# Attention and expert kernel: another order of the first two pairs' normalisation, routing and weight splits

### What does this kernel compute?

```python
x = x + wkv(w, u, layernorm(x), ctx)      # scan over 64 positions
h = layernorm(x)
probs = softmax(h @ gate_w)               # 256 -> 32
weight, sel = top_k(probs, 8)
weight = weight / sum(weight)             # tokens past an expert's capacity are dropped
y = down[e]( silu(h @ w_gate[e]) * (h @ w_up[e]) )
x = x + sum over chosen e of weight * y
```

### Which lines change?

The order of instructions on four engines is changed. On ScalarE the norm of the first pair stands ahead of the high split of slot 1's first part; its high part of h stands between the logarithm and the exponential of the second pair's inverse; slot 1's last high split moves into the first step. On TensorE the first pair's logits begin with a matmul of zeros over both tiles, then all terms with the high part of h, and the terms with the low part come last, behind the wait for it; the other units' logits have their low terms last, too. The transposes of the second pair's mixed values move behind the first transposes of W (the routing weights), and two `keep_clock` calls are shorter (13 and 3 matmuls for 14 and 5). On VectorE the two parts of `refine` are apart, and the addition of the second pair's mixed values moves behind the first step. On GpSimd one low split moves ahead of the first pair's power and one into the second step.

```diff
--- before.py
+++ after.py
@@ -409,11 +409,11 @@
                 power(u, u.first_norm)
             pool.wait_ge(gate_hi_ready, 1)
             pool.tensor_tensor(gate_lo[:], gate_sb[:], gate_hi[:].bitcast(F32), ALU.subtract).then_inc(gate_ready, 1)
-            split_low(0, 0, 0)
+            for part in range(2):
+                split_low(0, part, 0)
             power(first, first.second_norm)
-            for part in range(1, 3):
-                split_low(0, part, 0)
-            for part in range(3):
+            split_low(0, 2, 0)
+            for part in range(2):
                 split_low(1, part, 1)
 
             def product_low(n, k, p):
@@ -440,7 +440,7 @@
 
             third = later(2)
             turn(0, 0, PASSES, {(0, 0): [lambda: power(second, second.second_norm)],
-                                (0, 1): [lambda: power(third, third.first_norm)]}, split=(2,))
+                                (0, 1): [lambda: split_low(1, 2, 1), lambda: power(third, third.first_norm)]}, split=(2,))
             def tiles_beside(it, k):
                 at, back, _, front = cycle(it, k)
                 if at == 0:
@@ -516,10 +516,13 @@
             def norm_h(u):
                 norm_apply(u, x1, h_normed, u.second_norm)
 
-            def invert(u):
+            def begin_invert(u):
 
                 act.wait_ge(den_ready, u.n + 1)
                 chain.link(nc.scalar.activation(inv[u.slot][:], den_ps[u.slot], ACT.Ln))
+
+            def end_invert(u):
+
                 nc.scalar.activation(inv[u.slot][:], inv[u.slot][:], ACT.Exp, scale=-1.0).then_inc(inv_ready, 1)
 
             def spread_experts():
@@ -579,19 +582,20 @@
             exps(first)
             norm_x(second)
             exps(second)
-            invert(first)
+            begin_invert(first)
+            end_invert(first)
             act.wait_ge(gate_landed, 16)
             nc.scalar.activation(gate_hi[:], gate_sb[:], ACT.Copy).then_inc(gate_hi_ready, 1)
             for part in range(3):
                 split_high(0, part, 0)
             decay_factors(1, factors[1])
+            norm_h(first)
+            begin_invert(second)
+            take_h(first)
+            end_invert(second)
             split_high(1, 0, 1)
-            norm_h(first)
-            invert(second)
-            take_h(first)
-            for part in range(1, 3):
-                split_high(1, part, 1)
             route_exps(first_routed)
+            split_high(1, 1, 1)
 
             def step(n, k, p, between=(), tiles=None):
 
@@ -616,7 +620,8 @@
                             split_high(ahead % 2, k % GT, pair_before(half, it) * 2 + ahead, steps_of_last_user(half, it, ahead))
 
             third = later(2)
-            turn(0, 0, PASSES, {(0, 2): [lambda: norm_h(second), lambda: widen(first_routed)],
+            turn(0, 0, PASSES, {(0, 0): [lambda: split_high(1, 2, 1)],
+                                (0, 2): [lambda: norm_h(second), lambda: widen(first_routed)],
                                 (0, 3): [lambda: take_h(second), lambda: norm_x(third)],
                                 (0, 4): [lambda: route_exps(second_routed), lambda: exps(third), lambda: fetch_silu(0)],
                                 (1, 0): [lambda: widen(second_routed)],
@@ -701,17 +706,31 @@
                 if u is first_routed:
                     pe.wait_ge(gate_ready, 1)
                 pe.wait_ge(h_hi_ready, u.n + 1)
+
+                def operands(t):
+                    if u.slot == 2:
+                        return tile_hi[:], tile_lo[:]
+                    cols = slice((u.tile + t) * P, (u.tile + t + 1) * P)
+                    return h_hi[:, :, cols], h_lo[:, :, cols]
+
+                to = logits_ps[u.slot]
+                if u is first_routed:
+
+                    nc.tensor.matmul(to, zeros_bf[:, 0:P], zeros_bf[:, 0:u.tiles * E], start=True, stop=False)
+                    for t in range(u.tiles):
+                        hi, _ = operands(t)
+                        for g, k in ((g, k) for k in range(KT) for g in (gate_hi, gate_lo)):
+                            nc.tensor.matmul(to[:, t * E:(t + 1) * E], hi[:, k, :], g[:, k, :], start=False, stop=False)
                 pe.wait_ge(h_lo_ready, u.n + 1)
                 for t in range(u.tiles):
-                    if u.slot < 2:
-                        cols = slice((u.tile + t) * P, (u.tile + t + 1) * P)
-                        hi, lo = h_hi[:, :, cols], h_lo[:, :, cols]
-                    else:
-                        hi, lo = tile_hi[:], tile_lo[:]
-                    terms = [(a, b, k) for k in range(KT) for a, b in ((hi, gate_hi), (hi, gate_lo), (lo, gate_hi))]
+                    hi, lo = operands(t)
+                    terms = [(lo, gate_hi, k) for k in range(KT)]
+                    if u is not first_routed:
+                        terms = [(hi, g, k) for k in range(KT) for g in (gate_hi, gate_lo)] + terms
                     for n, (a, b, k) in enumerate(terms):
-                        last = nc.tensor.matmul(logits_ps[u.slot][:, t * E:(t + 1) * E], a[:, k, :], b[:, k, :],
-                                                start=(n == 0), stop=(n == len(terms) - 1))
+                        last = nc.tensor.matmul(to[:, t * E:(t + 1) * E], a[:, k, :], b[:, k, :],
+                                                start=(n == 0 and u is not first_routed),
+                                                stop=(n == len(terms) - 1 and (u is not first_routed or t == u.tiles - 1)))
                 last.then_inc(logits_ready, 1)
 
             def first_counts():
@@ -875,17 +894,17 @@
             pe.wait_ge(inv_ready, 1)
             keep_clock(3)
             turn_mixed(first)
-            keep_clock(14)
+            keep_clock(13)
             turn_h(first)
-            keep_clock(5)
+            keep_clock(3)
             logits(first_routed)
             project(0, 0, 0, 0, 0, 0, 0)
             project(0, 0, 0, 1, 0, 0, 0)
-            turn_mixed(second)
             project(1, 0, 0, 0, 0, 1, 0)
 
             third = later(2)
-            turn(0, 0, PASSES, {(0, 3): [lambda: logits(second_routed), lambda: turn_kv(third)],
+            turn(0, 0, PASSES, {(0, 0): [lambda: turn_mixed(second)],
+                                (0, 3): [lambda: logits(second_routed), lambda: turn_kv(third)],
                                 (1, 0): [first_counts],
                                 (1, 1): [lambda: turn_parts(first_routed)],
                                 (1, 3): [lambda: turn_parts(second_routed)],
@@ -1045,11 +1064,15 @@
                 all_fractions(u)
                 end_sums(u)
 
-            def refine(u):
+            def begin_refine(u):
 
                 s = u.slot
                 dve.wait_ge(inv_ready, u.n + 1)
                 link(nc.vector.tensor_tensor(den_ps[s], den_ps[s], inv[s][:], ALU.mult))
+
+            def end_refine(u):
+
+                s = u.slot
                 link(nc.vector.scalar_tensor_tensor(out=inv[s][:], in0=den_ps[s], scalar=2.0, in1=inv[s][:],
                                                     op0=ALU.subtract, op1=ALU.mult))
 
@@ -1158,7 +1181,8 @@
             sums_done = sums(first)
             fractions(first, *sums_done)
             weighed = begin_sums(second)
-            refine(first)
+            begin_refine(first)
+            end_refine(first)
             mix(first)
             q_done = scan_keys(second)
             add_mixed(first)
@@ -1166,11 +1190,11 @@
             p_done = scan_values(second, weighed)
             fractions(second, q_done, p_done)
             h_low(first)
-            refine(second)
+            begin_refine(second)
             largest(first_routed)
+            end_refine(second)
+            choose(first_routed)
             mix(second)
-            choose(first_routed)
-            add_mixed(second)
 
             def step(n, k, p, spreads):
 
@@ -1210,7 +1234,7 @@
                 add_output(0, q)
 
             third = later(2)
-            turn(0, 0, PASSES, {(0, 0): [(stats_h, second), (keep_chosen, first_routed)],
+            turn(0, 0, PASSES, {(0, 0): [(add_mixed, second), (stats_h, second), (keep_chosen, first_routed)],
                                 (0, 1): [(stats_x, third)],
                                 (0, 2): [(h_low, second)],
                                 (0, 3): [(largest, second_routed)],
```

### Where does the old version spend its time?

The page is one execution under the profiler, slowest core; times in us unless marked ns, Lnnn a source line. Parts: engine busy times, 40 slices in busy tenths (PEclk is TensorE's granted clock), DMA queues, the critical chain, the costliest instruction groups (busy, mean ns, idle before and its releaser), DMA issues.

```text
span 255.5 us, 4342 instructions
## 1 busy us (share of the span) xinstructions
PE 240.2 (94%) x1412; PEld 201.9 (79%) x1415; DVE 137.7 (54%) x353; ACT 131.8 (52%) x246; POOL 151.6 (59%) x141
## 2 busy tenths in 40 slices
PE   5658899999999999999999999999999999999993
PEld 2423889997887887888888788888888888888883
DVE  4596865983759827972886563242424242424243
ACT  2785568554695469359654713253535353535410
POOL 5136851349758694779476232376867686868630
PEclk9999999999999999999999999999999999999998
DMA  6940561000512505060504100002323242600002
GB/s 187 288 134 35 152 181 61 3 1 4 144 41 60 148 14 172 4 183 22 163 24 132 57 0 0 0 3 66 121 68 121 59 126 50 203 17 3 0 0 82
DMA packets 38413, 19.96 MB, mean 78 GB/s; under 512 B 29944, under 2 KB 38392, under 8 KB 38392
## 3 DMA queue, kind: packets, MB, share of 16 engines
q1 hardware_dynamic: 37544, 19.27, 26.1%
q10 hardware_dynamic: 848, 0.43, 0.6%
HBM read 18.65 MB, written 1.05 MB: 77 GB/s over the span
## 4 chain that ended last, share of the span: by engine, by line
PE 78%; SPq 6%; DVE 5%; ACT 3%; POOL 3%; DMA 2%; issue 2%; DVEq 0%; POOLq 0%; ACTq 0%
PE bank L759 47%; PE bank L799 25%; SPq L334 3%; DMA raw<-in_L_ffn_w_down_dram 2%; SPq L331 2%; PE bank L713 2%; POOL wlo L393 1%; DVE t_sb L1187 1%; PE bank L780 1%; POOL t_lo L424 1%; DVE t_sb L1181 1%; PE bank L694 1%; ACT t_hi L608 1%; ACT normed L508 1%; PE bank L670 1%
## 5 line engine op out<-in xcount | busy, mean ns | idle before, releaser
L424 POOL TENSOR_TENSOR t_lo<-t_sb,t_hi 128x512 fp32r<-128x512 f32 (+1 forms) x53 | 61.9, 1168 | 77.1 <-ACT t_hi L608 77.1
L759 PE MATMUL bank<-h_hi,whi 128*128 128x512 f32 (+1 forms) x216 | 84.5, 391 | 0.9 <-DVE t_sb L1187 0.4
L759 PE MATMUL bank<-h_hi,wlo 128*128 128x512 f32 (+1 forms) x216 | 79.8, 370 | 0.0
L759 PE MATMUL bank<-h_lo,whi 128*128 128x512 f32 (+1 forms) x216 | 79.7, 369 | 0.0
L393 POOL TENSOR_TENSOR wlo<-raw,whi 128x768 fp32r<-128x768 f32 x42 | 77.2, 1843 | 3.9 <-ACT whi L573 3.5
L608 ACT ACTIVATE t_hi<-t_sb 128x512 fp32r<-128x512 f32 (+1 forms) x54 | 31.4, 581 | 85.1 <-DVE t_sb L1187 85.0
L1181 DVE TENSOR_TENSOR t_sb<-bank,s_sb 128x512 f32<-128x512 f32 (+1 forms) x54 | 34.0, 629 | 72.8 <-ACT s_sb L601 36.1
L799 PE MATMUL bank<-whi,t_hi 128*128 128x256 f32 x192 | 49.7, 291 | 0.1
L799 PE MATMUL bank<-wlo,t_hi 128*128 128x256 f32 x192 | 48.1, 282 | 0.0
L759 PEld LDWEIGHTS bank<-h_hi,wlo 128*128 128x128 f32 x216 | 40.6, 188 | 7.7
L759 PEld LDWEIGHTS bank<-h_hi,whi 128*128 128x128 f32 x216 | 41.0, 190 | 6.4 <-DVE t_sb L1187 1.2
(11 more groups left out here) (123 smaller groups left out, 192.6 us busy)
## 6 DMA issues: line engine op xcount, KB each, us to landing
raw<-in_L_ffn_w_gate_dram SPq DMA_DIRECT2D x14, 384.0 KB
raw<-in_L_ffn_w_up_dram SPq DMA_DIRECT2D x14, 384.0 KB
raw<-in_L_ffn_w_down_dram SPq DMA_DIRECT2D x42, 128.0 KB
out_dram<-x SPq DMA_DIRECT2D x4, 256.0 KB, 2.5
x_sb<-in_x_dram SPq DMA_DIRECT2D x1, 512.0 KB, 7.0
ctx_tile<-in_ctx_dram SPq DMA_DIRECT2D x4, 128.0 KB, 5.8
x_sb<-in_x_dram SPq DMA_DIRECT2D x1, 256.0 KB, 3.6
ctx_sb<-in_ctx_dram SPq DMA_DIRECT2D x1, 256.0 KB, 5.0
```

The source lines that it names most:

```text
L424: pool.tensor_tensor(t_lo[k % 2][:, c], t_sb[:, c], t_hi[k % 2][:, c].bitcast(F32), ALU.subtract).then_inc(t_lo_ready, 1)
L759: last = nc.tensor.matmul(ps[:, c], up_weight(w, slot, part, k, j), h[:, k, tokens], start=(i == 0), stop=(i == len(terms) - 1))
```

### How long did it take before?

| | before |
|---|---|
| time, median of 3 runs | 257.98 us (257.68 to 261.2) |
| the profiled execution's own time | 257.4 us |
| its span in the profile | 255.5 us |
| TensorE busy | 240.2 us, 94% |
| VectorE, ScalarE, GpSimd busy | 137.7, 131.8, 151.6 us |
| mean granted TensorE clock | 0.997 |
| busy in the chain that ended last | TensorE 78% |

### Faster or slower?

New time over old: 0.9954, so close to no change.

The changed kernel took 256.93 us (median of 9 runs, 256.45 to 257.25), the kernel before 257.98 us (9 runs); the ratio is 0.9954, with a 95% interval of 0.9932 to 0.9976. So it is faster by 1.05 us, clear of the noise, and far within 2%.

The account below looks back on a forecast made before the run. From 22 to 35 us a chain of short operations over four engines feeding TensorE was taken as the bound; 1.0 + 0.9 = 1.9 us gained, less 0.7, left 1.2 to 1.3: likeliest 256.6 us, range 255.7 to 257.6.

Parts of the forecast that it names:

- The term for the norm and the high part: ScalarE before the first products: conversion (0.84 us) and exponential (0.63) out of the way, high part waiting for transposes: 1.0 us gained.
- The term for the logits: TensorE, first pair: eight of twelve logits matmuls, 0.11 us apart, run beside the low part's subtraction: 0.9 us gained.
- The term given back on VectorE: Second pair's addition (0.74 us) now stands between first and second product: 0.7 us of the 1.9 us lost.
- The low split moved into the loop: GpSimd: a low split of about 1.85 us delays the third step's low part, expected to be needed later still.
- The way to the other side, the clock: TensorE: shortened clock-keeping row lets granted clock fall by half over next 5 us of work: about 262 us; chance 0.03.

Follow-up runs that it names:

- the kernel with both low splits altered: Changed kernel with GpSimd's second low split back behind the first pair's power and slot 1's last low split behind the third step's low part: 256.75 us, ratio 0.9925.

### Why was the prediction right, and which of its terms were not?

The forecast was 256.6 us, from a sum that gave a gain of 1.2 to 1.3 us (off 257.98 that is 256.7 to 256.8; the forecast went 0.1 us further), within 2%. Measured were 256.93 us and a gain of 1.05 us, by the interval 0.6 to 1.8 us.

**The main cause.** In the kernel before, the first pair's norm on ScalarE stood behind a weight split, and that split could only begin when the transfer of a whole slot of weights had landed, at 21.93 us in its trace, by which GpSimd had the norm's scale all but ready (22.07). The norm began 0.63 us after its scale. The change puts the norm first, so the transfer is off the path. With the split put back ahead of the norm, and all else as changed, the kernel took 257.75 us, 1.0003 times the kernel before (0.9975 to 1.0030): the gain was gone. In that trace the norm began 0.80 us after its scale was ready. That place alone, put into the kernel before, made it 0.9975 times as long (0.9963 to 0.9988), so it gains by itself.

**The term for the norm and the high part, 1.0 us: the wait right, its cause not named.** The prediction saw that the norm waited for the split, and counted the split's own 0.84 us and part of the second pair's exponential, 0.63. The split's length is not what sets the loss: it ends 0.84 us after the weights land, whenever that is, and over eight traces they landed between 21.45 and 23.00 us. Measured from VectorE's addition ahead of it, the norm came 0.6 us earlier in five of the six traces that have it first (3.39 or 3.40 us for 4.00 before). In the trace of the changed kernel it gained nothing (3.98), because VectorE's negated mean was held up there. By each trace's own landing the place saves 0.15 to 1.52 us, about 1.0 in the middle; that is an estimate, by where the norm would have stood in the old order. Behind the norm the high part gained only 0.1 us (it began 2.00 us after the norm for 2.13 before), since it then waits for its transposes.

**The term for the logits, 0.9 us: right, a little large.** With all twelve matmuls behind the low part of h again, the largest logit came 0.70 us later after the high part, the second product too, and the kernel took 257.83 us, 1.0003 times the kernel before (0.9975 to 1.0032). So this order is as necessary to the net gain as the norm's place. From the norm to the first product the change gains 0.96 us, and with about 1.0 for the norm's place that makes gains of some 2 us (an estimate) against losses of 1.27, told next; without either gain nothing is left.

**The term given back on VectorE, 0.7 us: right, a little small.** The prediction said that the second pair's addition, now between the first and the second product, gives back its own length. The lead was 1.41 us at the first product and 0.55 at the second, 0.86 lost, with the addition (0.74 us) between them. TensorE began its next projection with the second product, 34.51 for 35.06, as was said. This is read from the two traces; no run moved the addition back. Nor did one undo the small moves alone: the two parts of `refine`, the place of the transposes, the shorter clock-keeping rows.

**The low split moved into the loop: wrong.** The prediction said that it delays the third step's low part, "which I expect to be needed later still". The fourth product waits for that low part (0.44 us idle), and behind that product come ScalarE's conversion, its next steps and TensorE's down products; the lead fell from 0.55 to 0.14 us. With that split alone moved behind the third step's low part, the fourth product was 0.41 us earlier against the second, the sixth kept it, and the kernel took 256.53 us. That is about the 0.3 us by which the forecast was too good.

**How much of it was luck.** That the total came so near is in part chance: the first term hangs on a landing that the prediction did not look at, and the low split was put at nothing.

**The way to the other side, the clock.** The prediction's way to a kernel slower by over 2% was that the shorter clock-keeping row lets TensorE's granted clock fall over the next 5 us. That did not happen: it was 1.00 from 21.3 to 253 us in the trace of after. Such a fall does occur, but not for that reason: in the kernel before with the norm's place alone altered, whose clock-keeping rows are the old, longer ones, the granted clock was 0.50 from 28.3 to 31.7 us, and the first product came 0.6 us later against the norm.

### What carries over to other kernels?

An instruction that waits for a transfer should not stand, on an engine that works its list in order, ahead of one that the path needs and whose inputs come sooner; how much it costs changes with the landing (21.45 to 23.00 us here), so the trace of one execution can understate it. Before a lead between two traces is put down to a change, look whether it was there already ahead of the first instruction that the change moves: 0.43 of the 1.41 us were. Follow a gained microsecond to the second and the fourth step before it is counted: counted from the norm, a lead of 0.96 us was 0.10 at the second product and a loss of 0.31 at the fourth, because an addition and a filler split moved to places where their own engines were free but their next products were awaited. Where parts of a change gain and others lose, undo them one at a time; two of them can each look like the whole gain.

### What did the runs show of the hardware that was not expected?

VectorE's negated mean (128x2) took 0.76 us where it takes 0.17, when it began at 20.35 while GpSimd's low splits ran until 21.08; it ended at 21.11. In the trace of before, the second pair's began at 33.51 beside a GpSimd operation that ran until 33.69, took 0.20 us and ended at 33.71. The Trainium skill, "SBUF — State Buffer", section "Who interferes with whom", says that a tensor_scalar of VectorE can, where its operands allow it, use a port pair shared with GpSimd, and that the second one to come is blocked until the first has finished. By that rule the operation would be held until GpSimd's has finished, and both traces agree in time; no run tests the ports apart from that. It made the norm about 0.6 us later in the trace of the changed kernel alone.

TensorE's granted clock near the start differs from execution to execution: it rose from 0.50 to 1.00 at 20.6, 21.0, 21.3, 21.5, 22.6 and 23.3 us in the six traces that have a record of it. The other two, those of before and of the kernel with both low splits altered, have none so early and show 1.00, but their clock-keeping matmuls too began every 0.43 us until about 21.5 us and every 0.22 us after. A mean granted clock can thus be too high for want of records, and the spacing of equal matmuls shows it. Where the clock stayed low until 22.6 and 23.3 us, the row of thirteen clock-keeping matmuls took 5.35 and 5.33 us (4.22 to 4.64 in the four other traces with thirteen), the transposes behind it had to wait for it, and the high part of h came 0.25 to 0.3 us later against the norm: work that is to keep the clock up can itself come onto the path when the clock is down.
